# Decoder layer on one core: fp16 products for the context projections, another order of waits and of steps

**Profile.** One profiled execution on the slowest core, in us unless ns is written; L12 is line 12 of the kernel. 1 busy time (PEld: TensorE's weight loads), 2 busy tenths in 40 slices (PEclk: granted clock), 3 DMA queues, 4 the chain that ended last, 5 costly groups with the idle time before them and its releaser, 6 DMA issues.

```text
span 733.2 us, 30290 instructions
## 1 busy us (share of the span) xinstructions
PE 671.0 (92%) x13053; PEld 469.0 (64%) x13053; DVE 550.5 (75%) x1483; ACT 439.5 (60%) x759; POOL 423.2 (58%) x469
## 2 busy tenths in 40 slices
PE   7999999899998999899999999999898998996754
PEld 6766676676666667576757666765676675665443
DVE  2656678787877879777887878788687876766577
ACT  2445556748384764838476574837557484865533
POOL 4131325858475685747578484757758573775544
PEclk9999999999999999999999999999999999999887
DMA  7012122715235251513425261343516325241310
GB/s 292 17 31 60 30 48 47 96 26 107 45 72 89 61 103 22 113 32 75 89 62 103 26 124 32 68 81 70 94 27 120 34 50 98 33 81 25 75 30 29
DMA packets 119847, 49.77 MB, mean 68 GB/s; under 512 B 110497, under 2 KB 110626, under 8 KB 119586
## 3 DMA queue, kind: packets, MB, share of 16 engines
q1 hardware_dynamic: 119714, 47.83, 33.4%
HBM read 16.88 MB, written 4.19 MB: 29 GB/s over the span
## 4 chain that ended last, share of the span: by engine, by line
PE 61%; POOL 13%; DMA 9%; issue 5%; DVE 4%; SPq 4%; ACT 2%; POOLq 0%; DVEq 0%; ACTq 0%
PE bank L332 7%; PE bank L315 7%; DMA cT<-cs 7%; PE bank L305 5%; PE bank L381 4%; POOL gs L1045 4%; POOL gall L1040 4%; PE bank L423 4%; PE bank L408 3%; SPq L1139 3%; PE bank L328 2%; PE bank L255 2%; PE bank L476 2%; PE bank L256 2%; PE bank L257 2%
## 5 line engine op out<-in xcount | busy, mean ns | idle before, releaser
L315 PE MATMUL bank<-Mh,GT 128*32 128x128 f32 x4096 | 128.1, 274 | 1.7 <-issue 1.1
L315 PEld LDWEIGHTS bank<-Mh,GT 128*32 128x32 f32 x4096 | 110.5, 110 | 23.2 <-ACT qT L541 9.1
L995 POOL TENSOR_SCALAR ve<-mv 128x4 f32<-128x4 f32 x64 | 13.4, 209 | 162.3 <-DVE mv L843 160.8
L866 DVE TENSOR_REDUCE mx<-bank 128x8 f32<-128x512 f32 x128 | 78.1, 683 | 18.4 <-PE bank L381 18.4
L1040 POOL TENSOR_TENSOR gall<-gall,lnr 128x512 f32<-128x512 f32 x56 | 71.1, 1279 | 34.0 <-DVE st L836 34.0
L817 DVE COPY GT<-bank 128x512 f32<-128x512 f32 x81 | 53.8, 685 | 37.0 <-PE bank L315 30.7
L305 PE MATMUL bank<-kp,xs 64*128 64x512 f32 x256 | 77.2, 620 | 0.0
L626 ACT ACTIVATE PT<-bank 128x512 f32<-128x512 f32 x128 | 64.5, 624 | 11.8 <-PE bank L408 11.8
L1045 POOL TENSOR_TENSOR gs<-gall,gs 128x512 f16<-128x512 f32 x56 | 64.6, 1164 | 8.9 <-ACT gs L673 8.5
L998 POOL TENSOR_TENSOR rstd<-ve,mhalf 128x4 f32<-128x4 f32 x64 | 64.9, 1015 | 5.3
L332 PE MATMUL bank<-Cb,qT 128*64 128x128 f32 x1024 | 66.8, 273 | 0.0
(11 more groups left out here) (174 smaller groups left out, 1630.4 us busy)
## 6 DMA issues: line engine op xcount, KB each, us to landing
xT<-in_xT SPq DMA_DIRECT2D x16, 256.0 KB, 3.0
xs<-in_x_nat SPq DMA_DIRECT2D x16, 256.0 KB, 2.6
cxT<-in_cxT SPq DMA_DIRECT2D x16, 256.0 KB, 3.8
out_y<-yo SPq DMA_DIRECT2D x16, 256.0 KB, 2.6
Qm<-in_Wvp SPq DMA_DIRECT2D x1, 1024.0 KB, 6.6
gT<-gs SPq DMA_TRANSPOSE x56, 3.5
gall<-in_Wff SPq DMA_DIRECT2D x1, 768.0 KB, 9.5
small<-in_small SPq DMA_DIRECT2D x1, 523.0 KB, 7.7
```

The lines of the kernel that those rows point to most:

```text
L315: m = e.matmul(bk[32 * j:32 * j + 32, tile(g_)], GT[b % 4][:, tile(hh, 32)], Mh[:, tile(hh)], start=True, stop=True)
L866: e.tensor_reduce(mx[s % 2][:, c0:c0 + 8], bank[uses["score", s, i][0]][:, :].rearrange("p (n k) -> p n k", k=64), AX.X, ALU.max).then_inc ...
```

**Starting point.**

| | before |
|---|---|
| time, median of 3 runs | 734.48 us (730.87 to 741.37) |
| profiled execution, its own time | 734.98 us |
| span in the profile | 733.2 us |
| TensorE busy | 671.0 us (92%) |
| VectorE busy | 550.5 us (75%) |
| ScalarE busy | 439.5 us (60%) |
| GpSimd busy | 423.2 us (58%) |
| shares of the chain that ended last | TensorE 61%, GpSimd 13%, DMA 9%, issue 5%, VectorE 4%, SyncE's queue 4%, ScalarE 2% |

**Reference program.**

```
x: (128, 64, 128)    ctx_1024: (128, 64, 128)       # float32; layernorm over the last axis, eps 1e-5
# 1: attention over the sequence with 16 heads of 64 and 32 random features
q, k, v = x @ Wq + bq, x @ Wk + bk, x @ Wv + bv
q_prime, k_prime = exp(q @ wq_feat), exp(k @ wk_feat)
context = einsum('bnhf,bnhd->bhfd', k_prime, v)
D_inv = 1 / (einsum('bnhf,bhf->bnh', q_prime, k_prime.sum(axis=1)) + 1e-6)
x = layernorm(x + einsum('bnhf,bhfd,bnh->bnhd', q_prime, context, D_inv) @ Wproj + bproj)
# 2: cross attention with 16 heads of 8; keys and values are projections of the context
Q, K, V = x @ Wq.T + bq, ctx_1024 @ Wk.T + bk, ctx_1024 @ Wv.T + bv
x = layernorm(x + softmax(Q K^T / sqrt(8)) V @ Wo.T + bo)
# 3: feed-forward with ternary weights, 128 -> 512 -> 128
h = layernorm(gelu(x @ ternary(W_fc).T)) * ln_w + ln_b
x = layernorm(x + h @ ternary(W_proj).T)
```

**Patch.** The two projections of the context (`kproj`, `vproj`) become three float16 products each in place of a float32 one. For this GpSimd splits each group's context (`csplit`) into the one buffer `cxs`, the context's load has one buffer where it had two, and the four cross-attention weights are split together (`xw`). In several ScalarE steps the wait for the PSUM bank is put ahead of the other waits. All three lists of steps have a new order; of these `PERIOD` is shown. The constant `ones` moves into another tile.

```diff
--- before.py
+++ after.py
@@ -31,26 +31,26 @@
 
 
 HEAD = """
...
 """
 PERIOD = """
-k0 k1 down0@4 down1@4 k2 score0@2 split@-1 score1@2 o0@1 o1@1 o2@1 o3@1 rows@2 st1@1 ap2@3 g0+ g1+ g2 g3+ down2@4 down3@4 q0 k3 st3@4 ab2@3 q1 xb
-prob0@2 ap1@1 prob1@2 x1s@1 ab1@1 ap3@4 c0 ks pv0@2 gs0@3 c1 loadx@-2 pv1@2 gs1@3 stat@3 up0@3 gl0@3 up1@3 loadc gl1@3 up2@3 up3@3 oturn0@2 q2 cs0@2
-oturn1@2 gh0@3 cs1@2 gh1@3 q3 kst g4 g5 g6 g7 qproj@1 kproj@1 c2+ gs2@3 c3+ dT c4 c5 gs3@3 c6 c7+ gl2@3 bc0 bc1 gl3@3 bc2 bc3 gh2@3 gh3@3 proj0@2
-vproj@1 proj1@2 st2@2
+k0 k1 down0@4 k2 down1@4 score0@2 score1@2 o0@1 o1@1 o2@1 o3@1 rows@2 xb g0+ g1+ st1@1 loadc g2+ g3 down2@4 ap2@3 down3@4 st3@4 ap1@1 q0 k3 ab2@3
+prob0@2 prob1@2 split@-1 c0 c1 ap3@4 pv0+@2 ks x1s@1 ab1@1 gs0@3 gs1@3 c2 pv1@2 up0@3 up1@3 up2@3 stat@3 up3@3 q1 oturn0@2 q2 oturn1@2 cs0@2 q3 kst g4
+g5 g6 g7 gh0@3 gh1@3 gs2@3 cs1@2 qproj@1 gl0@3 kproj@1 c3+ gl1@3 dT gs3@3 csplit c4 c5 c6+ c7+ gl2@3 proj0@2 proj1@2 st2@2 vproj@1 gh2@3 bc0 gh3@3 bc1
+bc2 bc3 gl3@3 loadx@-2
 """
 TAIL = """
...
 """
 
 
@@ -111,7 +111,7 @@
         Qm, Kg, PT, kp = [sb(f"Qm{i}", 2048) for i in two], sb("Kg", 2048), [sb(f"PT{i}", 2048) for i in two], sb("kp", 2048)
         gall, yo = sb("gall", 2048), [sb(f"yo{i}", 512) for i in two]
         g = [gall[:, 512 * t:512 * t + 512] for t in range(4)]
-        xs, xT, cxT = [sb(f"xs{i}", 512) for i in two], sb("xT", 512), [sb(f"cxT{i}", 512) for i in two]
+        xs, xT, cxT = [sb(f"xs{i}", 512) for i in two], sb("xT", 512), sb("cxT", 512)
         small1, small2, row1 = sb("small1", SMALL1[-1]), sb("small2", SMALL2[-1]), PT[0][0:1, 1280:1536]
         WkT, WqT, WvT, Wpj = [Qm[i // 2][:, 1024 * (i % 2):1024 * (i % 2) + 1024] for i in range(4)]
         Wfc, Wpr, lnb, tmp, tpr = g[0], g[1], g[2], g[3], yo[0]
...
@@ -133,12 +134,15 @@
         GT, Cb = [sb(f"GT{i}", 512) for i in range(4)], [sb(f"Cb{i}", 512) for i in range(8)]
         x1, x1T = [sb(f"x1{i}", 512) for i in two], sb("x1T", 512)
         x1s, x1h = sb("x1s", 1024, F16), x1T[:, :].bitcast(F16)
-        xWqh, xWql = sb("xWqh", 128, F16), sb("xWql", 128, F16)
+        xWh, xWl = sb("xWh", 512, F16), sb("xWl", 512, F16)
+        xWqh, xWkh, xWvh, xWoh = [xWh[:, 128 * i:128 * i + 128] for i in range(4)]
+        xWql, xWkl, xWvl, xWol = [xWl[:, 128 * i:128 * i + 128] for i in range(4)]
+        cxs = sb("cxs", 1024, F16)
         Km, Vblk = [sb(f"Km{i}", 512) for i in two], [sb(f"Vblk{i}", 2048) for i in two]
         Qu, OT = sb("Qu", 512), [sb(f"OT{i}", 512) for i in two]
         mx, Mrow, M2 = [sb(f"mx{i}", 64) for i in two], [sb(f"Mrow{i}", 128, F16, 64) for i in two], [sb(f"M2{i}", 1024, F16) for i in two]
         rs, cn, cT = [sb(f"rs{i}", 32) for i in two], [sb(f"cn{i}", 256) for i in two], [sb(f"cT{i}", 512, F16) for i in two]
-        cs, xWoh, xWol = [sb(f"cs{i}", 512, F16) for i in two], sb("xWoh", 128, F16), sb("xWol", 128, F16)
+        cs = [sb(f"cs{i}", 512, F16) for i in two]
         x2 = [sb(f"x2{i}", 512) for i in two]
         x2s, x2T = sb("x2s", 1024, F16), sb("x2T", 1024, F16)
         ms = x2s[:, :].bitcast(F32)
...
@@ -342,9 +346,11 @@
 
             def kproj(s):
                 bk, done = start("kproj", s)
-                w.wait_ge(s_small2, 16)
-                w.wait_ge(s_cx[s % 2], 16 * (s // 2 + 1))
-                e.matmul(bk[:, :], xWk[:, :], cxT[s % 2][:, :], start=True, stop=True).then_inc(done, 1)
+                w.wait_ge(s_xwl, 1)
+                w.wait_ge(s_cxl, s + 1)
+                e.matmul(bk[:, :], xWkh[:, :], cxs[:, 0:512], start=True, stop=False)
+                e.matmul(bk[:, :], xWkh[:, :], cxs[:, 512:1024], start=False, stop=False)
+                e.matmul(bk[:, :], xWkl[:, :], cxs[:, 0:512], start=False, stop=True).then_inc(done, 1)
 
             def qproj(s):
                 bk, done = start("qproj", s)
...
@@ -360,10 +366,12 @@
 
             def vproj(s):
                 bk, done = start("vproj", s)
-                w.wait_ge(s_small2, 16)
-                w.wait_ge(s_cx[s % 2], 16 * (s // 2 + 1))
+                w.wait_ge(s_xwl, 1)
+                w.wait_ge(s_cxl, s + 1)
                 for t in range(4):
-                    m = e.matmul(bk[:, tile(t)], cxT[s % 2][:, tile(t)], xWv[:, :], start=True, stop=True)
+                    e.matmul(bk[:, tile(t)], cxs[:, tile(t)], xWvh[:, :], start=True, stop=False)
+                    e.matmul(bk[:, tile(t)], cxs[:, tile(t)], xWvl[:, :], start=False, stop=False)
+                    m = e.matmul(bk[:, tile(t)], cxs[:, tile(4 + t)], xWvh[:, :], start=False, stop=True)
                 m.then_inc(done, 1)
 
             def score(s, tp):
...
@@ -528,16 +536,16 @@
                 copy("nbeta", 0, 0, nbeta[:, :], cols=128, scale=-1e-6)
 
             def kexp(s, t):
+                w.wait_ge(*filled("k", s, t))
                 if s > 0:
                     w.wait_ge(*filled("g", s - 1, 7))
-                w.wait_ge(*filled("k", s, t))
                 e.activation(kp[:, tile(t, 512)], bank[uses["k", s, t][0]][:, :], ACT.Exp).then_inc(emptied("k", s, t)[0], 1)
 
             def qexp(s, g_):
+                w.wait_ge(*filled("q", s, g_))
                 w.wait_ge(*emptied("wb", 0))
                 if s > 0:
                     w.wait_ge(*filled("o", s - 1, 3))
-                w.wait_ge(*filled("q", s, g_))
                 e.activation(qT[:, tile(g_, 512)], bank[uses["q", s, g_][0]][:, :], ACT.Exp, bias=qb[:, g_:g_ + 1]).then_inc(emptied("q", s, g_)[0], 1)
 
             def ksum(s):
@@ -557,9 +565,9 @@
                     w.wait_ge(*filled("o", s - 1, b // 2))
                 copy("c", s, b, Cb[b][:, :])
 
-            def xq():
+            def xw():
                 w.wait_ge(s_small2, 16)
-                e.activation(xWqh[:, :], xWq[:, :], ACT.Copy).then_inc(s_xqh, 1)
+                e.activation(xWh[:, :], xWall, ACT.Copy).then_inc(s_xwh, 1)
 
             def x1hi(s):
                 w.wait_ge(s_ln["1"], 4 * s + 4)
@@ -614,6 +622,7 @@
                 copy("rows", s, 0, Mrow[s % 2][:, :], parts=64, cols=128, scale=-1.0 / 128)
 
             def prob(s, tp):
+                w.wait_ge(*filled("prob", s, 4 * tp))
                 if s > 0:
                     w.wait_ge(*filled("pv", s - 1, tp))
                 else:
...
@@ -647,6 +652,7 @@
                 e.activation(x2T[:, 0:512], bank[uses["flip3", s, 0][0]][:, :], ACT.Copy).then_inc(s_x2hp, 1)
 
             def up(s, t):
+                w.wait_ge(*filled("up", s, t))
                 if s == 0:
                     w.wait_ge(*emptied("bias3", 0))
                     w.wait_ge(*emptied("sbar", 0))
...
@@ -971,6 +967,15 @@
                 w.wait_ge(s_xh, s + 1)
                 e.tensor_tensor(xl[p][:, :], xT[:, :], xh[p][:, :], ALU.subtract).then_inc(s_xl, 1)
 
+            def csplit(s):
+                w.wait_ge(s_cx, 16 * (s + 1))
+                if s > 0:
+                    w.wait_ge(*filled("kproj", s - 1))
+                    w.wait_ge(*filled("vproj", s - 1))
+                e.tensor_copy(cxs[:, 0:512], cxT[:, :]).then_inc(s_cxh, 1)
+                w.wait_ge(s_cxh, s + 1)
+                e.tensor_tensor(cxs[:, 512:1024], cxT[:, :], cxs[:, 0:512], ALU.subtract).then_inc(s_cxl, 1)
+
             def addbias(dst, src, bias):
                 return e.tensor_tensor(dst[:, :].rearrange("p (t d) -> p t d", t=4), src[:, :].rearrange("p (t d) -> p t d", t=4),
                                        bias[:, :].unsqueeze(1).to_broadcast([128, 4, 128]), ALU.add)
...
@@ -1106,11 +1111,9 @@
                 e.dma_start(xs[p][:, :], a["x_nat"][s]).then_inc(s_xs[p], 16)
 
             def loadc(s):
-                p = s % 2
-                if s > 1:
-                    w.wait_ge(*filled("vproj", s - 2))
-                    w.wait_ge(*filled("kproj", s - 2))
-                e.dma_start(cxT[p][:, :], a["cxT"][s]).then_inc(s_cx[p], 16)
+                if s > 0:
+                    w.wait_ge(s_cxl, s)
+                e.dma_start(cxT[:, :], a["cxT"][s]).then_inc(s_cx, 16)
 
             def rows(s):
                 p = s % 2
```

More of the change, by code:

```diff
@@ L33 @@
 HEAD = """
-small1 wb wk wq k0@0 xq k1@0 k2@0 WkT nbeta q0@0 WqT k3@0 Wvp zeros gam q1@0 bias2 loadx@0 ks+@0 small2 q2@0 q3@0 kst@0 biasA g0@0 g1@0 bv mh0 split@0
-g2@0 g3@0 mh1 Wff g4+@0 split@1 g5+@0 g6@0 g7+@0 loadx@1 c0@0 dT@0 c1+@0 loadx@2 c2@0 c3@0 c4+@0 c5@0 c6@0 xb@0 c7+@0 bc0@0 bc1@0 bc2@0 bc3@0 bias3
-sbar loadc@0 wo
+small1 wb WkT wk wq k0@0 k1@0 WqT k2@0 k3@0 q0@0 loadx@0 q1@0 g0+@0 zeros Wvp g1@0 g2@0 g3@0 split@0 mh0 mh1 ks+@0 q2@0 small2 gam q3@0 nbeta kst@0
+bias2 g4+@0 g5+@0 split@1 Wff g6@0 g7+@0 c0+@0 c1+@0 c2+@0 c3+@0 c4+@0 bv dT@0 c5@0 c6@0 xb@0 c7+@0 bias3 loadx@1 biasA bc0@0 bc1@0 bc2@0 loadx@2
@@ L37 @@
+loadc@0 bc3@0 csplit@0 sbar xw
 """
 PERIOD = """
-k0 k1 down0@4 down1@4 k2 score0@2 split@-1 score1@2 o0@1 o1@1 o2@1 o3@1 rows@2 st1@1 ap2@3 g0+ g1+ g2 g3+ down2@4 down3@4 q0 k3 st3@4 ab2@3 q1 xb
```

(50 more changed lines are left out.)

**Forecast.** The prediction took TensorE to bound the kernel, busy 671.0 of 733.2 us. From 734.5 us it took 9 for the projections and 15 for the order, and added 2 for new waits: 712 us, range 697 to 730.

**Effect.** Change in run time: -5.7%.

| | before | after |
|---|---|---|
| time, median | 735.03 us (4 runs, 730.87 to 741.37) | 694.05 us (4 runs, 692.31 to 695.41) |
| ratio, 95% interval | | 0.9434 (0.9362 to 0.9506) |
| profiled execution, its own time | 734.98 us | 693.77 us |
| span in the profile | 733.2 us | 692.0 us |
| TensorE busy | 671.0 us (92%) | 649.6 us (94%) |

The kernel is 41 us faster, nearly twice the 22 us that were forecast, and its time lies under the range. The steady part of the profiled executions has all of it: from the transpose of the second group's row maxima to that of the fourteenth's, twelve periods, TensorE's timeline goes from 112.15 to 621.26 us before (509 us) and from 110.06 to 577.87 us after (468 us). What lies ahead of that is 2 us shorter, what lies behind it 2 us longer.

The account below looks back on a forecast made before the run.

Parts of the forecast that it names:

- ScalarE's waits in another order: In ScalarE's steps: the changed order of waits should cost or bring nothing that can be seen; put at nothing.
- The order: SyncE's queue: `cs` transposes no longer behind those of `gl0`, `gl1`; gives back 15 of TensorE's 27.9 us wait.
- The projections: TensorE's key and value projections: 0.66 us each as three float16 products, not 0.95; 9 us saved over sixteen groups.
- GpSimd's split: GpSimd gains 16 splits of two operations, about 1.16 us each, 37 us in all; 2 us allowed for new waits.
- The way to the slow side: Split delays `gl2`, `gl3`; down projection stands still 3 us in 14 periods, old wait stays: 767 us; slower over 2%: 0.08.

**Why the prediction was wrong.**

The sign and two of the mechanisms held; the time did not: 712 us with 697 to 730 were forecast, and 694.05 us were measured. The change is worth 41 us and not 22. The main cause is a term that the prediction put at nothing: the place of one wait in ScalarE's Gelu step. Moving it alone was worth 19 us in the kernel before and 16 us in the kernel after (11 us there with float32 projections).

**The failed step: that ScalarE's waits in another order "should cost or bring nothing that can be seen, as all must have come anyway".** With nothing but the PSUM bank's wait of the Gelu step moved ahead, the kernel before went from 735.1 to 716.13 us, 19 us less; moved back in the kernel after, it cost 16 us. All waits must have come before the Gelu, but not before the table load that the built program has ahead of it. In this step the load stands behind the wait written last. With the bank's wait last, ScalarE was idle for 2.09 us in the period looked at and only then loaded the table, 1.28 us, with the bank full. With the bank's wait first, that wait stays on the Gelu, and the load runs in the idle time. The Gelus of a group and the statistics behind them then start some 1.3 us earlier. VectorE's `cn`, the normalised attention result, follows these statistics in program order, and the bank that it empties held up TensorE's `g` products (`kp` times `xs`) in each of twelve periods: 9.8 us of waits at the weight loads, gone with the moved wait, and 13.3 us less time in these products. The prediction's waits of TensorE are those of its matmuls; this one stood at the weight loads. Nor did it take in the 28.6 us of ScalarE's idle time ahead of the table loads, 0.3 us after.

The Trainium skill, page "ScalarE: Activation LUTs", section "What ACT_TABLE_LOAD costs", gives about 1283 ns for a load and a drain of about 1380 ns with it, some 2.66 us for each switch. The load agrees, 1283 ns in the mean of 15. The drain does not show: in the period of the kernel after, the load starts 0.02 us behind the ACTIVATE before it, and in that of the kernel before the Gelu starts 0.02 us behind the load.

**The order: "both `cs` steps stand ahead of every `gl`", 15 us.** Here the parts of the attention result (`cs`) go to the transposing DMA ahead of those of the Gelu activations (`gl`). Right in kind; the size depends on what else is in place. With the bank's wait already moved, putting two `gl` steps behind `cs` in the old period, and nothing else, went from 716.13 to 699.86 us, 16 us; TensorE's wait for the transposed attention result fell from 30.2 to 9.3 us. The other moves of the new order, with the bank waits first in other ScalarE steps, bring nothing more on balance: the kernel after with float32 projections, which has them all, takes 700.68 us. Taken first, without the moved wait of the Gelu step and with float32 projections, the new order gives 711.28 us, 24 us less than before and not 15: that wait of TensorE fell by 17 us, from 27.9 to 10.9, and the `g` products took 7.4 us less as well (77.2 to 69.8), of which the prediction had nothing.

**The projections: 9 us.** Right in kind, too large: with float32 projections put back the kernel takes 700.68 us, so they are worth 6.6 us. The prediction let a float16 projection take 0.66 us each; up to the next product it is 0.74 us for the key projection, where float32 took 0.95, and 0.76 us for the value projection, where it took 1.04 ahead of the same product. And they bring this only with the table load out of the way: with the wait last in the Gelu step the kernel takes 711.28 us with float32 and 710.05 us with float16 projections, 1.2 us with ranges that overlap. The Trainium skill, page "FP8 and Floating Point Precision", section "TensorE Precision Notes", counts four passes through the array for true float32; against three float16 products that makes a ratio of 1.33, an estimate, and the trace gives 0.95 / 0.74 = 1.28 for the key and 1.04 / 0.76 = 1.37 for the value projection.

**GpSimd's split: 37 us of work, 2 us of new waits.** The work is 28.3 us, as its first operation takes 0.61 us and not 1.16, and TensorE does not wait for it in the kernel after.

**The way to the slow side** did not happen, but part of it is near: with two `gl` steps ahead of `cs` again, and all else as after, the kernel takes 737.81 us. The old wait is back then (41.1 us) and GpSimd's split is held until the value projection (48.6 us in 14 waits), but the down projection, which the prediction had standing still, waits for 3.0 us in all.

The three parts do not simply add up. Taken in one order, 735.1 us less 19 for the wait, 16 for two words of the list and 6 for the projections with the rest gives the 694 us. But the wait alone brings 19 us and the order alone 24, both together 34. With the wait of the Gelu step left last and all else as after, the kernel takes 710.05 us, close to the 712 forecast; that closeness is luck, as the order was worth 24 us there and not 15, and the projections 1 and not 9. What was not tried is the split of the 16 us between GpSimd's program order and SyncE's queue, as the same words move both.

**What to carry to other kernels.**

Where an engine must load a table ahead of a step, look at which semaphore the load waits for: let it wait for what came long ago, and leave the wait for the data to the step itself. Read the waits of the weight loads beside those of the matmuls, and the idle time in front of an off-path engine's table loads; a late start there reached TensorE through VectorE, and 19 of 735 us hung on it. In lists that set the order of an engine and of a queue, put what is needed soonest first: two words of the list were worth 16 us. Measure a part both alone and with the others: the order was worth 24 us alone and the wait 19, but together 34.

**What the runs showed of the hardware that was not expected.**

A wait of TensorE can cost more than its length. In the kernel after with two `gl` steps put ahead of `cs`, a wait of 2.93 us was followed by 3.42 us at 0.50 of the clock (1.2 GHz), just when there was work again; products that took 0.22 us took 0.31 us. In the twelve steady periods of that profile there are eleven such stretches, 54.6 us together, and none in the kernel after; at half the clock they cost up to 27 us, an estimate from that sum. The mean granted clock was 0.944 in that execution and 0.949 to 0.966 in the nine others, against 0.978 to 0.985 in the kernel after. Undoing that one piece of order cost 44 us, where putting it into the kernel before with the wait moved had brought 16; the half clock is a part of that difference, and how large a part no run shows by itself. The kernel before has three such stretches in its steady part, behind waits of 1.6 to 2.2 us, 10.2 us together, and with the wait moved three again, with `cs` ahead as well none: so up to 5 of the 16 us, an estimate from half of that sum, may be the clock's.
